# Biases and residual rows added in the PSUM accumulation of a small vision transformer with routed experts

**Profile.** How to read it: one execution, slowest core, us unless ns; L and a number is a source line. 1 busy time by engine, 2 the same in 40 slices (tenths; PEclk the granted TensorE clock), 3 DMA queues, 4 the chain that set the end, 5 groups by cost and what they waited for, 6 DMA issues and landing times.

```text
span 138.4 us, 2987 instructions
## 1 busy us (share of the span) xinstructions
PE 116.0 (84%) x1041; PEld 96.3 (70%) x1041; DVE 82.1 (59%) x273; ACT 61.0 (44%) x188; POOL 63.4 (46%) x77
## 2 busy tenths in 40 slices
PE   6999974988793999777799999999999999999000
PEld 2589943735673335545799999999699999998000
DVE  0003889677878775999779547657253455670042
ACT  2200037355725010411847776677267676676000
POOL 7901230000000087830818788877778875545300
PEclk9999999999997579999779999999999999999965
DMA  4999999999400011109001113911101600100063
GB/s 109 313 347 400 271 195 150 285 371 368 159 5 0 0 38 58 43 24 277 9 2 38 50 53 74 293 47 52 57 38 47 204 38 38 43 38 38 38 190 113
DMA packets 18414, 17.01 MB, mean 123 GB/s; under 512 B 3169, under 2 KB 14593, under 8 KB 18401
## 3 DMA queue, kind: packets, MB, share of 16 engines
q1 hardware_dynamic: 16352, 13.60, 35.8%
q0 software_dynamic: 1472, 3.03, 6.1%
q10 hardware_dynamic: 576, 0.21, 0.6%
HBM read 11.28 MB, written 5.55 MB: 122 GB/s over the span
## 4 chain that ended last, share of the span: by engine, by line
PE 63%; DVE 16%; DMA 7%; ACT 4%; issue 3%; DVEq 2%; SPq 1%; POOL 1%; POOLq 0%; ACTq 0%
PE bank L512 21%; PE bank L522 19%; PE bank L369 7%; PE bank L378 6%; DMA x_sb<-in_x_t 4%; PE bank L498 2%; DVE spread L822 2%; PE bank L384 2%; DMA v_sb<-pair_y 2%; DVEq L921 2%; DMA pair_y<-v_sb,ids 2%; PE bank L430 1%; PE bank L410 1%; PE bank L487 1%; DVE spread L774 1%
## 5 line engine op out<-in xcount | busy, mean ns | idle before, releaser
L691 ACT ACTIVATE hid<-bank,wbuf 128x128 f32<-128x128 f32 x120 | 34.2, 368 | 19.3 <-PE bank L512 19.1
L350 POOL DMA_INDIRECT pair_y<-v_sb,ids x30 | 32.2, 1073 | 13.1 <-ACT v_sb L681 8.4
L512 PE MATMUL bank<-slots_t,wbuf 128*128 128x128 f32 x240 | 32.9, 282 | 0.8 <-ACT slots_t L670 0.8
L321 POOL DMA_INDIRECT sorted_x<-n_sb,dest x16 | 16.7, 1046 | 35.7 <-DVE dest L890 28.5
L522 PE MATMUL bank<-wbuf,hid 128*128 128x128 f32 x240 | 32.5, 279 | 0.3 <-ACT hid L691 0.3
L922 DVE COPY wbuf<-experts 128x1028 f32 x30 | 23.1, 784 | 16.1 <-PE bank L522 12.2
L512 PEld LDWEIGHTS bank<-slots_t,wbuf 128*128 128x128 f32 x240 | 30.0, 197 | 1.9 <-ACT slots_t L670 1.0
L522 PEld LDWEIGHTS bank<-wbuf,hid 128*128 128x128 f32 x240 | 29.8, 195 | 0.5 <-ACT hid L691 0.5
L378 PE MATMUL bank<-ones 128*128 128x512 bf16 x71 | 21.2, 453 | 1.2 <-POOL ones L276 1.2
L378 PEld LDWEIGHTS bank<-ones 128*128 128x128 bf16 x71 | 7.8, 113 | 10.6 <-issue 5.2
L369 PEld LDWEIGHTS bank<-wtok_sb,x_sb 128*128 128x128 f32 x96 | 11.4, 198 | 1.6 <-DMA x_sb<-in_x_t 1.3
(11 more groups left out here) (129 smaller groups left out, 125.5 us busy)
## 6 DMA issues: line engine op xcount, KB each, us to landing
experts<-in_w SPq DMA_DIRECT2D x16, 256.0 KB, 6.6
x_sb<-in_x_t SPq DMA_DIRECT2D x7, 384.0 KB, 7.1
sorted_x<-zeros SPq DMA_DIRECT2D x2, 975.0 KB, 15.9
x_sb<-sorted_x SPq DMA_DIRECT2D x2, 780.0 KB, 5.6
v_sb<-pair_y SPq DMA_DIRECT2D x8, 128.0 KB, 2.3
out_tokens<-hbo_sb SPq DMA_DIRECT2D x8, 64.0 KB, 1.7
pair_y<-v_sb,ids POOLq DMA_INDIRECT x30, 2.3
x_sb<-sorted_x SPq DMA_DIRECT2D x2, 195.0 KB, 2.7
```

The costliest lines, as they stand in the source:

```text
L321: pool.indirect_dma_start(out=sorted_x[half], out_offset=bass.IndirectOffsetOnAxis(ap=dest[:, half, k, j:j + 1], axis=0), in_=n_sb[:, half ...
L350: pool.indirect_dma_start(out=pair_y[half], out_offset=bass.IndirectOffsetOnAxis(ap=ids[:, half, t:t + 1], axis=0), in_=y_sb[:, half, t], ...
L512: last = nc.tensor.matmul(bank[HID_BANKS[n % 2]][:, c * P:(c + 1) * P], wbuf[:, n % RING, c * P:(c + 1) * P], slots_t[:, r % 2, b * P:(b + ...
L691: nc.scalar.activation(hid[:, par, c], bank[HID_BANKS[par]][:, c * P:(c + 1) * P], ACT.Gelu, bias=wbuf[:, buf * ROUND + b, B1_AT + c:B1_AT ...
```

**Timings so far.**

- time, median of 3: 140.86 us (140.6 to 141.05)
- profiled execution: 140.21 us, span in the profile 138.4 us
- TensorE busy: 116.0 us, 84% of the span
- VectorE, ScalarE, GpSimd busy: 82.1, 61.0, 63.4 us
- chain that ended last, by engine: TensorE 63%, VectorE 16%, DMA 7%, ScalarE 4%
- expert matmuls, lines 512 and 522: 32.9 and 32.5 us busy, 0.8 and 0.3 us idle before them
- fillers, line 378: 71 matmuls, 21.2 us busy
- ScalarE copy of a bank, line 611: 597 ns
- granted TensorE clock, 41 to 43, 45.1 to 49, 51 to 54 us: 1.00, 0.50, 1.00 of full
- granted TensorE clock, 66.5 to 68, 68 to 70, 70 to 72 us: 0.80, 0.50, 0.80
- weights of half 1's attention normalised (VectorE, line 813): 51.28 to 51.97 us

**Computes.**

```python
h = patches(x) @ W_tok.T + b_tok                 # 768 -> 128
n = layernorm(h)
q, k, v = n @ Wq + bq, n @ Wk + bk, n @ Wv + bv  # 8 heads of 16, 16 tokens an image
h = h + softmax(q @ k.T * 128 ** -0.5) @ v @ Wo + bo
z = layernorm(h)
y = layernorm(z) * ln_g + ln_b
idx, vals = top2(y @ w_r.T + b_r)                # 8 experts
mixed = sum(softmax(vals) * expert[idx](y))      # 128 -> 512, gelu, -> 128
out = h + z + mixed
```

**Change tried.** Half 0's patch bias is put into the bank by a matmul of a row of ones (1 x 128) with the bias row, ahead of the patches, which then accumulate on it. VectorE takes half 0's statistics from the bank, and ScalarE copies the bank to `h_sb`. Half 1 keeps the VectorE addition. For both halves, a bias matmul and a matmul of the identity with `h_sb` put rows and output bias into the projection's bank before the projection, which accumulates on them. VectorE takes the statistics from that bank, and ScalarE copies it to `h_sb` once the statistics have been read. GpSimd's additions of the output bias and VectorE's two residual additions are gone. The first bias row has a DMA of its own, and fewer fillers run beside the new matmuls.

```diff
@@ GpSimd
-            pool.wait_ge(s_rows, 16)
-            for half in range(HALVES):
-                pool.wait_ge(s_h, half + 1)
-                hs = slice(half * HG, (half + 1) * HG)
-                nc.gpsimd.tensor_tensor(hbo_sb[:, hs], h_sb[:, hs], rows_sb[:, 2:3].to_broadcast([P, HG, D]),
-                                        ALU.add).then_inc(s_hbo, 1)
@@ TensorE
+            def biased(to, row):
+                nc.tensor.matmul(bank[to][:].rearrange("p (g d) -> p g d", d=D), one_row[:],
+                                 rows_sb[0:1, row:row + 1].to_broadcast([1, HG, D]), start=True, stop=False)
+
+            def bias_and_rows(half):
+                to = (7, 0)[half]
+                biased(to, 2)
+                nc.tensor.matmul(bank[to][:].rearrange("p (g d) -> p g d", d=D), ident[:],
+                                 h_sb[:, half * HG:(half + 1) * HG], start=False, stop=False)
...
                     last = nc.tensor.matmul(bank[(7, 0)[half]][:, j * D:(j + 1) * D], att_t[:, half, j * P:(j + 1) * P],
-                                            wqkvo[:, 3], start=True, stop=True)
+                                            wqkvo[:, 3], start=False, stop=(j == HG - 1))
...
-            pe.wait_ge(s_pool, 3)
-            keep_running(7, 9)
+            pe.wait_ge(s_pool, 4)
+            keep_running(7, 4)
+            pe.wait_ge(s_bias, 16)
+            biased(0, 0)
+            keep_running(7, 1)
             patches(0)
             patches(1)
...
             project_v(1)
-            keep_running(1, 7)
+            pe.wait_ge(s_kt, HALVES)
+            bias_and_rows(0)
+            keep_running(1, 3)
             weighted(0)
-            pe.wait_ge(s_kt, HALVES)
             project(0)
...
             transposes(bank[4], weights_of(1), s_pT)
-            keep_running(0, 10)
+            bias_and_rows(1)
+            keep_running(1, 5)
             weighted(1)
             project(1)
@@ ScalarE
+            def embedded():
+                act.wait_ge(s_stats, 1)
+                nc.scalar.activation(h_sb[:, 0:HG], bank[0][:].rearrange("p (g d) -> p g d", d=D),
+                                     ACT.Identity).then_inc(s_h, 1)
+
+            def residual(half):
+                act.wait_ge(s_stats, HALVES + half + 1)
+                nc.scalar.activation(h_sb[:, half * HG:(half + 1) * HG],
+                                     bank[(7, 0)[half]][:].rearrange("p (g d) -> p g d", d=D),
+                                     ACT.Identity).then_inc(s_res, 1)
...
+            embedded()
             rows_transposed(0)
...
             attended(0)
+            residual(0)
             copy_scores(1)
...
             attended(1)
+            residual(1)
             to_router(1)
@@ VectorE
-            def moments(src, half):
+            def moments(src):
                 for j in range(HG):
-                    last = nc.vector.bn_stats(st6[:, j], src[:, half * HG + j])
-                link(last)
+                    last = nc.vector.bn_stats(st6[:, j], src[:, j * D:(j + 1) * D])
+                last.then_inc(s_stats, 1)
+                stats[0] += 1
+                dve.wait_ge(s_stats, stats[0])
...
             def residual(half):
-                hs = slice(half * HG, (half + 1) * HG)
-                dve.wait_ge(s_hbo, half + 1)
                 dve.wait_ge(s_o, half + 1)
-                nc.vector.tensor_tensor(h_sb[:, hs], bank[(7, 0)[half]][:].rearrange("p (g d) -> p g d", d=D),
-                                        hbo_sb[:, hs], ALU.add).then_inc(s_res, 1)
-                dve.wait_ge(s_res, half + 1)
-                moments(h_sb, half)
+                moments(bank[(7, 0)[half]])
```

More of the change, by code:

```diff
@@ L79, in vit_tower @@
         one_d = sb("one_d", [P, P])
+        one_row = sb("one_row", [1, P])
         lnb_d = sb("lnb_d", [P, P])
@@ L96, in vit_tower @@
         h_sb = sb("h_sb", [P, GROUPS, D])
-        hbo_sb = sb("hbo_sb", [P, GROUPS, D])
+        acc = sb("acc", [P, GROUPS, D])
         z_sb = sb("z_sb", [P, GROUPS, D])
         n_sb = sb("n_sb", [P, GROUPS, ROW])
-        acc = hbo_sb
         y_t = sb("y_t", [P, HALVES, HT])
@@ L152, in vit_tower @@
         dest = sb("dest", [P, HALVES, 2, HG], i32)
-        ended = sb("ended", [P, TILES, EXPERTS])
+        ended = lnb_d[:, 0:TILES * EXPERTS].rearrange("p (t e) -> p t e", e=EXPERTS)
         tile_f = sb("tile_f", [P, TILES])
@@ L184, in vit_tower @@
         s_x0b = sem("s_x0b")
+        s_bias = sem("s_bias")
         s_wtok = [sem(f"s_wtok{k}") for k in range(2)]
@@ L191, in vit_tower @@
             sem(n) for n in ("s_lnb", "s_wrg", "s_wrm", "s_wrc", "s_res", "s_roots", "s_norm2"))
-        (s_patch, s_h, s_hbo, s_norm, s_tr, s_yt) = (
-            sem(n) for n in ("s_patch", "s_h", "s_hbo", "s_norm", "s_tr", "s_yt"))
+        (s_patch, s_h, s_stats, s_norm, s_tr, s_yt) = (
+            sem(n) for n in ("s_patch", "s_h", "s_stats", "s_norm", "s_tr", "s_yt"))
         (s_qkv, s_qt, s_kt, s_vp, s_qbd, s_qbda, s_sc, s_sub, s_exp, s_p) = (
@@ L276, in _ @@
             nc.gpsimd.memset(ones[:], 1.0).then_inc(s_pool, 1)
+            nc.gpsimd.memset(one_row[:], 1.0).then_inc(s_pool, 1)
             nc.gpsimd.memset(ones8[:], 1.0).then_inc(s_const, 1)
@@ L291, in _ @@
                            allow_small_or_imprecise_dtypes=True).then_inc(s_const, 1)
-            pool.wait_ge(s_pool, 3)
+            pool.wait_ge(s_pool, 4)
             nc.gpsimd.affine_select(out=ident[:], in_=ident[:], compare_op=ALU.not_equal, fill=1.0, base=0,
@@ L298, in _ @@
                                     pattern=[[-SEQ, IPG]], channel_multiplier=1).then_inc(s_pool, 1)
-            pool.wait_ge(s_pool, 4)
+            pool.wait_ge(s_pool, 5)
             nc.gpsimd.affine_select(out=mask16[:], in_=mask16[:], compare_op=ALU.is_ge, fill=0.0, base=SEQ - 1,
@@ L331, in rows_normalised @@
             def rows_normalised():
+                pool.wait_ge(s_res, 2)
                 pool.wait_ge(s_roots, 2)
@@ L369, in patches @@
                         last = nc.tensor.matmul(bank[half][:, j * D:(j + 1) * D], patches_sb[:, g, c], wtok_sb[:, c],
-                                                start=(c == 0), stop=(c == KC - 1))
+                                                start=(c == 0 and half == 1),
+                                                stop=(c == KC - 1 and (half == 1 or j == HG - 1)))
                     last.then_inc(s_patch, 1)
@@ L598, in _ @@
         def _(act):
-            act.dma_start(rows_sb[:], rows).then_inc(s_rows, 16)
+            act.dma_start(rows_sb[0:1], rows[0:1]).then_inc(s_bias, 16)
+            act.dma_start(rows_sb[1:P], rows[1:P]).then_inc(s_rows, 16)
             act.dma_start(cols_sb[:], cols).then_inc(s_cols, 16)
@@ L734, in _ @@
             chain = [0]
+            stats = [0]
             def link(ins):
@@ L787, in _ @@
             dve.wait_ge(s_rows, 16)
+            dve.wait_ge(s_bias, 16)
             def embedded(half):
-                hs = slice(half * HG, (half + 1) * HG)
                 dve.wait_ge(s_patch, HG * (half + 1))
-                nc.vector.tensor_tensor(h_sb[:, hs], bank[half][:].rearrange("p (g d) -> p g d", d=D),
-                                        rows_sb[:, 0:1].to_broadcast([P, HG, D]), ALU.add).then_inc(s_h, 1)
-                dve.wait_ge(s_h, half + 1)
-                moments(h_sb, half)
+                if half:
+                    hs = slice(half * HG, (half + 1) * HG)
+                    nc.vector.tensor_tensor(h_sb[:, hs], bank[half][:].rearrange("p (g d) -> p g d", d=D),
+                                            rows_sb[:, 0:1].to_broadcast([P, HG, D]), ALU.add).then_inc(s_h, 1)
+                    dve.wait_ge(s_h, half + 1)
+                    moments(h_sb[:, hs].rearrange("p g d -> p (g d)"))
+                else:
+                    moments(bank[half])
                 link(nc.vector.tensor_scalar(var[:, 0], mv[:, :, 1], EPS, None, ALU.add))
@@ L848, in once_normalised @@
             def once_normalised(half):
+                dve.wait_ge(s_res, half + 1)
                 normalise(z_sb, h_sb, half, rstd[:, 0], s_z)
@@ L890, in place @@
                 nc.vector.tensor_copy(dest[:, half], dest_f[:]).then_inc(s_dest, 1)
-                link(nc.vector.tensor_tensor(ended[:], tile_no[:].unsqueeze(2).to_broadcast([P, TILES, EXPERTS]),
+                link(nc.vector.tensor_tensor(ended, tile_no[:].unsqueeze(2).to_broadcast([P, TILES, EXPERTS]),
                                              tile_end[:].unsqueeze(1).to_broadcast([P, TILES, EXPERTS]), ALU.is_ge))
-                link(nc.vector.tensor_reduce(tile_f[:], ended[:], AX, ALU.add))
+                link(nc.vector.tensor_reduce(tile_f[:], ended, AX, ALU.add))
                 nc.vector.tensor_scalar(tile_expert[:, half], tile_f[:], float(EXPERTS - 1), None,
@@ L971, in _ @@
             embedded(0)
+            dve.wait_ge(s_h, 1)
             normalise(n_sb, h_sb, 0, rstd[:, 0], s_norm)
```

**Estimate beforehand.** It took the kernel to be bound by a chain alternating between TensorE, VectorE and ScalarE, then by TensorE alone. Losses of 0.4 and 0.85 us made about 1.2 us slower: 142.0 us, range 140.9 to 143.0.

**Outcome.** Change in run time: +6.8%.

The changed kernel takes 150.19 us (median of 4 runs, 148.11 to 150.41) against 140.96 us before (4 runs, 140.6 to 141.1): ratio 1.068, 95% interval 1.058 to 1.079. The profiled execution took 150.36 us, close to the median, with a span of 148.6 us. Two of the four runs, the profiled one among them, lie over 1.5% above the fastest (148.11) and count as slow runs; the mean of the other two is 149.07 us, so that the slowdown is 8.1 us by these and 9.2 us by the medians.

The account below looks back on a forecast made before the run.

Parts of the forecast that it names:

- the sum: Loss before half 0's attention product plus loss at the second residual: 0.4 + 0.85 = about 1.2 us slower.
- the patch stage gains nothing and loses nothing: Patch stage: half 0's statistics start 0.7 us earlier, but its rows queue on TensorE behind half 1's patches; no gain.
- The first term of the sum: Before half 0's attention product: two fp32 matmuls and three fillers replace seven fillers, starting it 0.4 us later.
- taking the addition off VectorE in the first residual buys nothing: First residual: the 0.69 us addition leaves VectorE without gain, as the choice of experts follows the router's matmuls on TensorE.
- The second term: Second residual: transposes wait for statistics and ScalarE's copy instead of one VectorE addition, 0.85 us later.
- these transposes as what the first slots stand behind: Second residual: router, first slots and first expert tile all stand behind TensorE's transposes, delayed 0.85 us.
- The chance that the stretch at half clock over the 28 fillers would come out shorter: Half clock, 45.1 to 49 us: if shorter, fillers end up to 1.8 us earlier, time 140.2 us; no separate chance.
- The one at the first expert tiles, which by the prediction longer idleness might lengthen: Expert stage: longer idleness before it may lengthen the slow-clock stretch there; no size given.
- a delay ahead of the first expert tile is not made up behind it: Expert stage: matmuls follow with hardly an idle stretch, so whatever delays the first expert tile delays the end.

**Why the prediction was wrong.**

**The main cause was not in the sum at all: it is the load of 127 of the 128 rows of biases, 19.9 us instead of 3.6.** The prediction forecast a slowdown of 1.2 us, 0.4 in front of half 0's attention product and 0.85 at half 1's residual. The step that failed is the one before these: that the patch stage gains nothing and loses nothing, with half 0's statistics simply starting 0.7 us earlier. It named the new matmuls, the statistics and the copy, and put at nothing, without a word, the load of the bias rows, which the change cuts into 1 and 127 partitions. The load of 127 partitions landed 19.9 us after its issue, where all 128 in one had taken 3.6 us, and VectorE waits for it before its first work: 21.24 us instead of 12.50, and 7.6 us lost where VectorE adds half 1's patch bias (25.39 us instead of 17.79). That split alone, put into the kernel before, made it 148.38 us against 141.97, ratio 1.045 (1.039 to 1.051), with that addition at 25.25 us. Taken out of the changed kernel by one load of 128 it brought the ratio down from 1.068 to 1.023, and by a cut into 16 and 112 partitions to 1.012. So the split is 6.4 us (148.38 less 141.97) to 7.9 us (1.068 less 1.012, times 141) of a slowdown of 8.1 us (by the two faster runs) to 9.6 us (by the ratio).

**Why 127 is slow.** One DMA engine carries it: no two packets of its rows ever ran at the same time, where up to 11 did with 128 in one load. Just before the rows landed, from 19 to 21 us, the mean share of the 16 DMA engines was 0.07, at 26 GB/s; the load raised its semaphore in two steps (1.72 and 21.22 us), where the load of 128 had 16 (3.58 to 4.33 us). The packets of its rows took 9.5 us in all, and for most of the rest of the 19.9 us they waited their turn: 48 of the 126 steps from one row to the next were 0.18 to 0.20 us, as from 19.05 us on, where a row of 0.065 us and a packet of 0.12 us from SyncE's queue alternate. With 16 and 112 partitions up to 13 packets of the rows ran at once, 112 landed in 3.7 us, and the loads of 16, 112 and 128 raised their semaphores in 16 steps each. What sets the number of engines was not shown. The other loads suffer too, since some of their packets take turns with the rows: patch loads landed after 13.6 us instead of 7.1, and their last packet ended at 21.61 us instead of 14.34, though 15 of 16 of their packets had started by 13.96 us, against 13.30 before.

**The patch stage had a second loss, also left out.** The bias matmul and five fillers in place of nine keep TensorE at half rate for longer: in the kernel before, the fillers follow each other every 0.427 us at first and every 0.216 us from 6.22 us on. That work alone, put into the kernel before, gave 142.75 us against 140.33, ratio 1.020 (1.008 to 1.032): two fillers took 1.06 us until 11 us, where the kernel before was at 0.59 from 6.2 us. The trace's record of the granted clock agrees: its first entry is at full and begins at 11.91 us there and at 5.95 us in the kernel before; earlier stretches have no entry, and the views print 1.00 for them. In all eight traces a filler that ended before that entry took 0.61 to 0.63 us, and one that started behind it 0.38 us, up to 40 us. What lifts the rate was not shown. Whether the one-row matmul or the smaller number of fillers holds the rate down was not separated. In the change as a whole this loss was hidden behind the load of 127 rows: half 1's addition came at 25.39 us, and at 25.25 with the split alone. It shows once the load is repaired: with 16 and 112 partitions half 1's addition was 1.77 us late, and 0.53 us with the old patch stage put back beside it. The ratios, 1.012 (1.005 to 1.019) and 1.011 (1.006 to 1.016), cannot tell what that gains at the end; the traces of these two kernels say 1.3 us of span. The stretches of lower granted clock moved from kernel to kernel (0.50 from 43.50 to 50.33 us in the kernel before, from 67.91 to 74.74 in the changed kernel with one load): 28 fillers took 6.2 to 9.0 us.

**The first term of the sum, 0.4 us before half 0's attention product, was mis-sized.** The prediction put two fp32 matmuls and three fillers in the place of seven fillers there. It measured 0.70: from the transposes of the weights to the product it is 4.24 us, and was 3.54. Two fp32 matmuls and three fillers take 2.76 us (40.60 to 43.36), where seven fillers and the wait behind them took 2.16 (32.61 to 34.77); that is 0.60, and 0.10 us more lie in the transposes and the value projection ahead. The prediction's own durations, 1.98 and 0.72 us, would already have given 0.54.

**The step that taking the addition off VectorE in the first residual buys nothing held.** Half 0's choice of experts started right when the router's matmuls ended, after VectorE had waited 0.71 us for them.

**The second term, 0.85 us because half 1's rows come from ScalarE's copy behind the statistics, held in the trace of the changed kernel:** from VectorE's first work on the residual to the transposes it is 1.56 us, and was 0.73, so 0.83. What it costs the end was not shown. In the changed kernel with one load, VectorE copying the rows itself shrank the handover by 0.69 us and the time stayed (145.2 after 144.76 us), because TensorE then waited 1.3 to 1.4 us for the first slots in both. The prediction named these transposes as what the first slots stand behind; the load of the slots also hangs on half 0's choice of experts and eight indirect DMAs, and where the bias load was repaired that branch ended last. With 16 and 112 partitions, from the choice to the first expert tile it was 23.6 us, as in the kernel before, with the slower handover in it.

**Without the split the forecast of 1.2 us would have been near, in part by luck.** With 16 and 112 partitions the whole change cost 1.6 us (143.53 after 141.97). But of the 2.4 us by which the first expert tile was late there, 1.77 were there at half 1's patch-bias addition, which the sum did not have, and the second term had no part in it.

**The chance that the stretch at half clock over the 28 fillers would come out shorter did not come true:** they took 9.00 us after 8.69, and the entry of 0.50 in the granted clock over them is 6.83 us long in both traces. The one at the first expert tiles, which by the prediction longer idleness might lengthen, is 3.41 us in both (67.39 to 70.81 us before, 76.54 to 79.96 after). And that a delay ahead of the first expert tile is not made up behind it held: 9.68 us there, 10.2 at the end.

**What to carry to other kernels.**

Read every DMA in a diff as carefully as the arithmetic, above all its partition count: cutting one row off a tile of 128 leaves 127, and here that cost 6.4 us by itself, where the whole change with the cut at 16 cost 1.6. If the first row is wanted early, cut at 16, as here, where 16 and 112 landed in 2.3 and 3.7 us, or keep the load of 128 and load that row once more into a tile of its own (the latter was not tried). When fillers ahead of the first real work are exchanged for an fp32 matmul, read the rate at which that work starts from the durations: here two fillers beside the patches took 1.06 us until 11 us, where they had taken 0.59 from 6.2 us on.

**What the runs showed of the hardware.**

- A load of 127 partitions of 1.5 KB took 19.9 us, one of 112 partitions 3.7 us and one of 128 3.6 us, all on the same queue beside the same other loads. It held up the queues as well: the next issue of ScalarE's queue took 4.84 us instead of 0.46, and the issue of two zero fills 14.17 us instead of 7.21.
- A load of 127 partitions on ScalarE's queue raised its semaphore in two steps (1.72 and 21.22 us), one of 16, 112 or 128 partitions in 16 steps (2.54 to 3.12, 4.40 to 4.90 and 3.58 to 4.33 us). On the one engine left at work, from 19.05 to 21.6 us, packets of the two queues alternated (0.065 us for 1536 bytes, 0.12 us for 3072).
- A matmul of one partition with 512 fp32 columns took 2.07 us at 4.2 us (kernel with one load) and 1.12 us at 40.6 us (changed kernel), as long as one of the identity with 128 partitions (1.12 us). A single row was no cheaper.
- The record of the granted clock began with an entry at full: at 5.95 us in the kernel before, 5.54 to 15.10 in the others. Until then there was no entry and the views print 1.00, while two fillers took 1.06 us instead of 0.59. A 1.00 at the start of a trace is no measurement.
